# Twelve matmuls of the output projection dealt out as 2, 8 and 2 between the transposes of P, and two conversions put earlier on VectorE

## The diff under test

It is in the order of instructions alone; the same instructions run on the same engines. On PE `project_out(n, begin, end)` takes a range of the twelve matmuls in place of a list of heads: matmuls 0 and 1 stand ahead of `transpose_p(n, 1)`, 2 to 9 behind it, 10 and 11 behind `transpose_p(n, 2)`. Its waits for `o_lo` and `w_lo` go with matmul 0. On DVE `w_high` moves from behind `normalise(n, 2)` to behind `normalise(n, 1)`, ahead of `mask_min(n, par, 2)`, and `kt_low(n+1)` moves from behind `pt_low(n, 1)` to ahead of it. DVE's part:

```diff
                 normalise(n, 1)
+                if first:
+                    w_high(PIECES - 1, 1)
+                if w:
+                    w_high(n + PIECES, par)
                 mask_min(n, par, 2)
...
                 if n + 1 < B:
                     make_mask(n + 1)
-                if first:
-                    w_high(PIECES - 1, 1)
-                if w:
-                    w_high(n + PIECES, par)
...
                 if nxt:
                     qt_low(n + 1)
+                    kt_low(n + 1)
                 pt_low(n, 1)
-                if nxt:
-                    kt_low(n + 1)
                 normalise(n, 3)
```

PE's part:

```diff
-            def project_out(n, heads):
-                if heads[0] == 0:
+            def project_out(n, begin, end):
+
+                if begin == 0:
                     pe.wait_ge(o_lo, n + 1)
                     pe.wait_ge(w_lo, (n // B) * PIECES + PIECES)
                 at = group_at(n) + WWO
-                for h in heads:
-                    last = product(pe, misc_ps, lambda k: o_pair[:, k, h, :],
-                                   lambda k: w_pair[:, k, ds(at + h * HID, HID)], h == 0, h == REP - 1)
-                if heads[-1] == REP - 1:
+                for i in range(begin, end):
+                    h, (j, k) = i // 3, ((0, 0), (0, 1), (1, 0))[i % 3]
+                    last = pe.matmul(misc_ps, o_pair[:, j, h, :], w_pair[:, k, ds(at + h * HID, HID)],
+                                     start=i == 0, stop=i == 3 * REP - 1)
+                if end == 3 * REP:
                     last.then_inc(wo_done, 1)
...
+                if not first:
+                    project_out(n - 1, 0, 2)
                 transpose_p(n, 1)
                 if not first:
-                    project_out(n - 1, (0, 1, 2))
+                    project_out(n - 1, 2, 10)
                 transpose_p(n, 2)
                 if not first:
-                    project_out(n - 1, (3,))
+                    project_out(n - 1, 10, 12)
```

More of the change, by code:

```diff
@@ L1165, in _ @@
             values(NT - 1, 1, False)
-            project_out(NT - 1, range(REP))
+            project_out(NT - 1, 0, 3 * REP)
             def transpose4(bank, src):
```

## What the kernel has to compute

```python
q = einsum('bsd,ed->bse', x, Wq)   # 32 heads of 128
k = einsum('bsd,ed->bse', x, Wk)   # 8 heads of 128
v = einsum('bsd,ed->bse', x, Wv)
q, k = rope(rmsnorm(q)), rope(rmsnorm(k))
k_all = concat(k_cache[pages], k)  # 512 cached keys and 128 new ones
v_all = concat(v_cache[pages], v)
scores = q @ k_all.T / sqrt(128)   # cached keys past the sequence's length masked
o = softmax(scores) @ v_all        # 4 query heads for each key head
x = x + einsum('bse,de->bsd', o, Wo)
```

## Baseline

| | |
|---|---|
| median of 3 runs | 1541.6 us (1541.53 to 1541.81) |
| the profiled execution | 1539.51 us, its span 1537.7 us |
| PE busy | 1468.6 us, 96% of the span |
| PEld busy | 1267.7 us, 82% |
| DVE busy | 1117.8 us, 73% |
| ACT busy | 851.5 us, 55% |
| POOL busy | 750.0 us, 49% |
| attention's steps | from about 35 us to 1170 us of the span |
| chain that ended last | PE 72%, DVE 18%, issue 7% |

### Profiler output for the unedited kernel

One profiled execution on the slowest core, in us unless ns is written; L12 is line 12 of the kernel. 1 busy time (PEld: TensorE's weight loads), 2 busy tenths in 40 slices (PEclk: granted clock), 3 DMA queues, 4 the chain that ended last, 5 costly groups with the idle time before them and its releaser, 6 DMA issues.

```text
span 1537.7 us, 27396 instructions
## 1 busy us (share of the span) xinstructions
PE 1468.6 (96%) x8254; PEld 1267.7 (82%) x8254; DVE 1117.8 (73%) x2224; ACT 851.5 (55%) x2024; POOL 750.0 (49%) x700
## 2 busy tenths in 40 slices
PE   3899999999999999999999999999997998999999
PEld 2788888888888888888888888888886776888887
DVE  4788888888888888888888888888885554122212
ACT  1566666666666666666666666666653233332331
POOL 5555565555655566555565555654440002433442
PEclk9899999999999999999999999999998999999999
DMA  4422222222222222222222222213202301331331
GB/s 123 136 62 77 59 59 65 63 67 72 59 64 65 62 75 60 63 65 71 67 59 64 64 65 74 59 46 110 52 15 59 87 0 39 108 102 51 104 102 63
DMA packets 107461, 105.99 MB, mean 69 GB/s; under 512 B 35873, under 2 KB 79393, under 8 KB 107073
## 3 DMA queue, kind: packets, MB, share of 16 engines
q1 hardware_dynamic: 107328, 104.42, 23.9%
HBM read 97.91 MB, written 2.10 MB: 65 GB/s over the span
## 4 chain that ended last, share of the span: by engine, by line
PE 72%; DVE 18%; issue 7%; ACT 1%; DMA 1%; POOL 1%; DVEq 0%; SPq 0%; ACTq 0%; POOLq 0%
PE banks L279 21%; PE banks L281 21%; PE banks L280 21%; PE banks L1106 8%; DVE pt_pair L739 3%; DVE k_sin L727 3%; DVE q_cos L720 3%; DVE kv_raw L733 2%; DVE w_pair L785 2%; DVE o_pair L739 1%; DVE k_cos L727 1%; DMA w_raw<-in_w_att 1%; PE banks L1171 1%; POOL w_pair L430 1%; DVE kv_raw L734 0%
## 5 line engine op out<-in xcount | busy, mean ns | idle before, releaser
L580 ACT ACTIVATE prob<-prob,nbias 128x640 f32<-128x640 f32 x256 | 210.2, 822 | 168.7 <-DVE nbias L763 168.7
L763 DVE CUSTOM_DVE_ANT_0 prob<-banks,mask,q_rs 128x640 f32<-128x640 f32 x256 | 219.5, 874 | 66.5 <-PE banks L281 66.4
L739 DVE TENSOR_TENSOR pt_pair<-banks,pt_pair 128x640 fp32r<-128x640 f32 x256 | 209.4, 818 | 61.2 <-ACT pt_pair L576 61.1
L576 ACT ACTIVATE pt_pair<-banks 128x640 fp32r<-128x640 f32 x256 | 179.2, 700 | 62.0 <-PE banks L1106 62.0
L1106 PE MATMUL banks<-ident,prob 128*128 128x128 f32 x1280 | 184.2, 275 | 19.1 <-DVE pt_pair L739 19.1
L773 DVE TENSOR_SCALAR prob<-prob,rsum 128x640 f32<-128x640 f32 x256 | 193.1, 754 | 9.1
L279 PE MATMUL banks<-w_pair,x_pair 128*128 128x256 f32 (+1 forms) x512 | 179.2, 350 | 21.1 <-POOL w_pair L430 21.1
L1106 PEld LDWEIGHTS banks<-ident,prob 128*128 128x128 f32 x1280 | 150.6, 141 | 49.7 <-issue 31.8
L509 POOL TENSOR_TENSOR fw_pair<-w_raw,fw_pair 128x1280 fp32r<-128x1280 f32 (+1 forms) x44 | 98.5, 2260 | 162.2 <-ACT fw_pair L672 154.6
L280 PE MATMUL banks<-w_pair,x_pair 128*128 128x256 f32 (+1 forms) x512 | 173.8, 339 | 0.0
L281 PE MATMUL banks<-w_pair,x_pair 128*128 128x256 f32 (+1 forms) x512 | 173.7, 339 | 0.0
(11 more groups left out here) (198 smaller groups left out, 3708.6 us busy)
## 6 DMA issues: line engine op xcount, KB each, us to landing
kv_raw<-in_kv SPq DMA_DIRECT2D x1024, 32.0 KB, 1.7
w_raw<-in_w_att SPq DMA_DIRECT2D x64, 320.0 KB, 3.0
w_raw<-in_fw SPq DMA_DIRECT2D x66, 256.0 KB, 2.9
x_raw<-in_xT SPq DMA_DIRECT2D x64, 256.0 KB, 3.1
w_raw<-gu_b SPq DMA_DIRECT2D x44, 64.0 KB, 2.9
acc<-in_x SPq DMA_DIRECT2D x1, 2048.0 KB, 10.5
w_raw<-in_w SPq DMA_DIRECT2D x2, 1024.0 KB, 5.3
out_x<-acc SPq DMA_DIRECT2D x8, 256.0 KB, 2.3
```

The costliest lines, as they stand in the source:

```text
L576: act.activation(pt_pair[:, 0, h].rearrange("p c n -> p (c n)"), pt_ps, ACT.Copy).then_inc(pt_hi, 1)
L580: act.activation(prob[:, h, :], prob[:, h, :], ACT.Exp, bias=nbias[:, h:h + 1], scale=-1.0, accum_out=psum_row[:, h:h + 1]).then_inc(exped, 1)
L739: dve.tensor_tensor(pair[1], src, pair[0].bitcast(F32), ALU.subtract).then_inc(lo_sem, 1)
L763: dve.tensor_tensor_reduce(out=prob[:, h, :].rearrange("p (a n) -> p a n", a=2), in0=score_ps[h % 2][:, :, 0:HALF], in1=mask[:, n % B, :]. ...
```

## Measured

Change in run time: -1.3%.

The changed kernel takes 1519.9 us in the median of six runs (1517.0 to 1522.4), against 1541.6 for the kernel before in six runs (1537.0 to 1541.8). The ratio over all these runs is 0.9866, with a 95% interval of 0.9848 to 0.9884. The forecast was 1523, with a range of 1516 to 1530.

What follows compares the result with a forecast made beforehand. PE sets the pace, its `transpose_p(n, 1)` waiting for DVE's `pt_low(n, 0)`, 0.36 us late a steady step. Gains 16.7 + 2.6 + 0.2, less 1.0, make 18.5 us: 1541.6 to 1523, range 1516 to 1530.

Steps and rivals of the forecast that it cites:

- T1: PE's start of `transpose_p(n, 1)`, counted from `transpose_p(n, 0)`; 0.36 us late in steady steps before, forecast in time at +2.88.
- T2: PE's start of `transpose_p(n, 2)`; forecast 0 to 0.04 us late in steady steps, 0.31 late in steps 1 to 6.
- The sum: Whole kernel: 16.7 us from steps 7 to 55, 2.6 from 1 to 6, 0.2 at the end, less 1.0 in step 0.
- T3: PE's start of the transposes of head 3, the group after T2; the experiments' label.
- T0: PE's start of `transpose_p(n, 0)`, from which positions in a step are counted; the experiments' label.
- Step 0: First step: the moved `w_high` waits for weight piece 8, `mask_min` 2 starts near 46.4, net loss 1.0 us.
- the slower rival: Ahead of `mask_min` 2: POOL holds `w_high` through two instructions, a step takes 18.3 us, total 1583; chance 0.06.
- PE's edit alone covers the 0.36.: Two output matmuls ahead of T1 take 0.47 us, so PE's split alone hides T1's 0.36 wait.
- `kt_low` is free: it fills DVE's wait.: Ahead of `pt_low(n, 1)`, `kt_low`'s 0.60 us fills DVE's wait for ACT's `pt_high(n, 1)` at no cost.
- No wait left: Rival at T2: it is in time and restarts vanish, total 1516 to 1518 us; chance 0.10.
- POOL pushed back: Rival: `w_high` delays `k_rs` and the rotation's product by 0.2 us, a step of 17.35, total 1534.5; chance 0.09.
- The wait only moves: Rival: T2 becomes as late as T1 was and the time stays at 1541 us; chance 0.07.

Runs made afterwards that it cites:

- e3: The kernel before with only `w_high` moved ahead of `mask_min` 2: 1519.7 us, ratio 0.9867.
- e5: The change, but with `kt_low` behind `pt_low(n, 1)` again as in the kernel before: 1530.9 us, ratio 0.9956.
- a1: The change run again, unaltered, in later rounds against the kernel before: 1520.7 us, ratio 0.9883.
- e1: The kernel before with only PE's part, `project_out` as 2, 8 and 2, and DVE's old order: 1536.6 us, ratio 0.9983.
- e4: The change with `project_out` split as 2, 9 and 1: 1519.3 us, ratio 0.9862.
- e12: e4 with `add_attention(n - 1)` also ahead of `pt_low(n, 2)` on DVE: 1517.6 us, ratio 0.9861.
- e6: The change with one more 512-column instruction of `w_high`'s kind on DVE ahead of `w_high`, steps 8 to 55: 1520.6 us, ratio 0.9884.
- e14: The change without the move of `w_high`, which stays behind `normalise` 2: 1536.3 us, ratio 0.9981.
- e2: The kernel before with only DVE's two moves, `w_high` and `kt_low`; output projection still 9 and 3: 1533.3 us, ratio 0.9963.
- e7: The change with two 512-column additions, the second waiting for the first, on DVE ahead of `w_high`, steps 8 to 55: 1591.0 us, ratio 1.0342.

## Looking back

### Why the prediction was right, point by point

**What bounds the kernel.** Right. T1 waited for `pt_low(n, 0)`, and e3 shows that one instruction in DVE's run behind `mask_min` 2 was the whole of it: 17.17, as the steps without `w_high` had it in the earlier trace rows.

**The positions.** Forecast: T1 at +2.88, T2 at +5.31, `kt_low` at +3.61, `pt_low(n, 1)` at +4.36, T2 free at +5.62 in steps 1 to 6. Measured: +2.86, +5.32, +3.62, +4.35, +5.63. To these the time owes that it was right up to T2.

**What lies behind T2.** Luck. The sum took the distances from T2 to T3 and on to the next T0 as given, without following what DVE does there. They held only because `normalise` 3 came to stand 0.37 ahead of `x_low` (605.89 and 606.26), which the prediction did not foresee; had it come behind, a step would have been about 17.43 as in e5 and nearly all of the gain gone.

**The sum.** In the profiled executions, steady steps: 49 x (17.495 - 17.16) = 16.4 against 16.7 forecast. (The prediction's quotient for a step, 402.42 / 23, is 17.50 and not 17.49.) Steps 1 to 6: 6 x (17.88 - 17.47) = 2.5 against 2.6. Up to T0 of step 62 (1134.50 before, 1115.43 after) the gain is 19.1, of which 0.3 stands ahead of T0 of step 0. Then 1.6 is lost again by the start of block 1 (1170.94 and 1153.50), where I had put a gain of 0.2. The 0.2 is there: from T0 of step 63 to the last product with the values it is 9.81 against 9.96. Most of the loss is that product itself, from its first matmul to the output projection 6.48 against 5.12. From 1142.7 to 1145.5 the granted clock is 0.50, the lower of its two levels (1.2 GHz), where in the kernel before it is 1.00 (2.4 GHz) all through this product, though PE had waited 1.65 just ahead of it in both. It is no effect of the split: e3, which has the old one, shows 6.45, and e5, which has the new one, has no matmul of it at the lower clock. Between executions of one kernel the granted clock of the whole run varies (0.985 to 0.991 in the six of the change), and with it the time, by 5 us.

**Step 0.** Half of the mechanism was right, `mask_min` 2 stands behind a DMA wait, at 45.77 and not 44.72; the size was off. Piece 8 landed 4.2 after its issue and not 5.7 as in the earlier trace rows. But the delay of 1.05 is not that wait alone. The second `w_high` took 1.01 and not 0.49, since it began 0.62 behind POOL's product of the query rotation and ended 0.35 after it: the slower rival's mechanism, in this one step (DVE, then POOL):

```profile
44.84 1.01 DVE L785 TENSOR_SCALAR w_pair<-w_raw 128x640 fp32r<-128x640 f32 x1 [1.71 <-DMA w_raw<-in_w_att]
...
44.22 1.28 POOL L458 TENSOR_TENSOR q_sin<-q_sb,tabs 128x512 f32<-128x512 f32 x1 [1.67 <-ACT q_sb L531]
```

Most of the delay was paid back by the two `w_high`s no longer standing behind. The term of 1.0 us measured 0.1 over the step in this execution and 0.5 in a1.

**"PE's edit alone covers the 0.36."** The step that failed. It covers T1's wait, but e1 gave a step of 17.44. I had followed the two chains to T2 and stopped there. Behind T2 `normalise` 3 at 1.35, which starts behind `x_low`, delayed T3 by 0.12 and the key projection by 0.15, and I had the row.

**"`kt_low` is free: it fills DVE's wait."** The size was off. Its move costs nothing where it stands, but it brings `normalise` 3 ahead of `x_low`, and without it (e5) the step is 0.27 longer. The three edits do not add up: `w_high` alone gives 0.33, PE's part alone 0.06, both moves on DVE 0.10, `w_high` with PE's part 0.06, `kt_low` with PE's part 0.02, all three 0.34. `kt_low` alone was not run. Each edit ends one wait and most bring another forward. The change as a whole is worth what the move of `w_high` is worth alone.

**The rivals.** No wait left: not in the change, and not quite in e4 or e12; the nearest to it was 17.14 and not 17.09, 0.02 a step or 1 us in the steady steps, not 6. POOL pushed back: not in the steady steps, `k_rs` ended at 596.74 and took its 0.84 as before, and `w_high` ran in 0.49; with 0.4 us more on DVE (e6) it was, by 0.34, at no cost. The wait only moves: not with all three edits, but it is what e14 and e2 do. Slower: the mechanism exists. In the steady steps `w_high` starts 0.88 ahead of the rotation's product (596.22 and 597.10) and escapes it; in e7 it starts 0.45 behind, 1.3 later, is held for 1.10, and the kernel takes 1.51 more a step, additions included. In step 0 of the change it is held for 0.52.

**The rule on the shared port.** In e1 `normalise` 3, second, waited for all of `x_low`; in e14 it was first and `x_low` took 0.29 longer; in e7 `w_high` waited for the rotation's product. All of that is what the Trainium skill, page SBUF — State Buffer, section "SBUF: two separate sides", says: whoever is first has the ports for the whole instruction. `w_high` beside `k_rs`, 0.49, is not: POOL's powers on a few columns did not hold DVE up in any run here. The powers themselves were longer: `k_rs` took 0.58 in step 0 of the change, where no conversion of DVE ran beside it, 0.84 in the steady steps, where it starts while `normalise` 1 runs, and 1.18 in e6.

### What to carry to other kernels

When a wait of the engine that sets the pace is filled, follow every group that comes after it until the order repeats, not only the next one: here the wait reappeared two groups on. Where one instruction takes unlike times for like work (0.55 and 1.35), look for what runs beside it on another engine, and ask on which side of that an edit puts it. And try the smallest part alone before the whole: one moved line had all of the gain.

### What the runs showed of the hardware

DVE's `normalise` 3 and POOL's `x_low` exclude each other, whichever starts first: 0.13 us ahead of `x_low` (e14), `normalise` 3 ran in 0.55, and 0.29 us behind it (e1) it took 1.35. The second of the two ends at a fixed distance behind the first: `normalise` 3 ended 0.35 after `x_low` in e1, and `x_low` 1.16 after `normalise` 3 in the change and in e14. The shortest step that any run showed took 17.14 us, where the shortest that each distance showed (2.86, 2.64, 2.54 and 9.04) add up to 17.08. Part of the 0.06 is the late key projection (e4) and the late T3 (e12); the rest stays open.
